# One more embedding table by one-hot product, one fewer by gather, in a DLRM tower

### Which function is being tuned?

```python
# ids: (512, 27) int32; tables: 27 of 1000 to 125000 rows x 128, float32; dense_ctx: (512, 16)
e = jnp.stack([tbl_0[ids[:, 0]], ..., tbl_26[ids[:, 26]]], axis=1)      # (512, 27, 128)
z = jnp.einsum('bfd,bgd->bfg', e, e)[:, tril_i, tril_j]                 # 351 dot products per sample
h = jnp.concatenate([z, dense_ctx], axis=1)                             # (512, 367)
h = jnp.maximum(h @ W_top1 + b_top1, 0.0)                               # 367 -> 512
h = jnp.maximum(h @ W_top2 + b_top2, 0.0)                               # 512 -> 256
y = h @ W_top3                                                          # 256 -> 1
```

### What does the change do?

Feature 18 (1250 rows, 10 chunks of 128) is looked up as the thirteenth table; 14 features are gathered, 56 gathers. In six of the thirteen tables ScalarE makes the last two one-hots and VectorE the rest. ET keeps the values of two samples for a feature side by side; TensorE's products read it with a stride of two elements, and the host orders the samples to match. Turn 9 comes ahead of the products, turn 10 ahead of those of tile 1, and the counts at which gathers are held back are others.

```diff
-LOOKED = [0, 3, 6, 9, 14, 17, 20, 21, 23, 24, 25, 26]
-GATHERED = [[1, 2, 4, 5], [7, 8, 10, 11], [12, 13, 15, 16], [18, 19, 22]]
+LOOKED = [0, 3, 6, 9, 14, 17, 20, 21, 23, 24, 25, 26, 18]
+GATHERED = [[1, 2, 4, 5], [7, 8, 10, 11], [12, 13, 15, 16], [19, 22]]
-CHUNKS = [8] * N_LOOK
+CHUNKS = [8] * (N_LOOK - 1) + [10]
+NEAR = 2
-COMPARED = [n - 1 for n in CHUNKS]
+TWO = (1, 4, 6, 8, 11, 12)
+COMPARED = [n - 2 if f in TWO else n - 1 for f, n in enumerate(CHUNKS)]
+FOUND_AT = [0, *accumulate(n - m for n, m in zip(CHUNKS, COMPARED))]
-ONEHOTS_BEFORE = {n: min(COMPARED_AT[N_LOOK], (7 * n - 18) // 3) for n in range(4, 40)}
-CHUNKS_BEFORE = {n: CHUNK_AT[N_LOOK] - 9 + 3 * (n - 40) for n in range(40, 43)}
-LAYERS_FROM = 52
-QUARTERS_BEFORE = {n: n - 42 if n < LAYERS_FROM else 3 * QUARTERS for n in range(43, LAYERS_FROM + 1)}
+ONEHOTS_BEFORE = {n: COMPARED_AT[(n - 3) // 3] + 1 + n % 3 * 2 for n in range(4, 42)}
+CHUNKS_BEFORE = {n: CHUNK_AT[N_LOOK] - 14 + 3 * (n - 42) for n in range(42, 47)}
+LAYERS_FROM = 51
+QUARTERS_BEFORE = {**{n: 2 * (n - 46) for n in range(47, LAYERS_FROM)}, LAYERS_FROM: 3 * QUARTERS}
...
-        ET = sb("ET", [P, batch, SLOTS])
+        ET = sb("ET", [P, batch // NEAR, SLOTS, NEAR])
...
-                        first = t * P + 64 * h + 2 * (r * STEPS + n)
-                        two = ET[:, first:first + 2, :]
+                        pair, place = divmod(r * STEPS + n, NEAR)
+                        first = (t * P + 64 * h) // NEAR + 2 * pair
+                        two = ET[:, first:first + 2, :, place]
...
             turn(8)
+            look_up(12)
+            turn(9)
             fill(3)
             products(0, 0)
...
-            turn(9)
+            turn(10)
             products(1, 0)
             products(1, 1)
             products(1, 2)
-            turn(10)
             turn(11)
...
             def last_onehot(f):
...
+                for c in range(COMPARED[f], CHUNKS[f]):
+                    act.activation(distance[:, c - COMPARED[f], :], ids_row[:, f % ROWS, :], ACT.Abs,
+                                   bias=vocab[:, VOCAB_AT[f] + c:VOCAB_AT[f] + c + 1], scale=-1.0).then_inc(distance_ready, 1)
+                for c in range(COMPARED[f], CHUNKS[f]):
+                    at = CHUNK_AT[f] + c
+                    act.wait_ge(distance_ready, FOUND_AT[f] + c - COMPARED[f] + 1)
+                    if at >= ONEHOTS:
+                        act.wait_ge(chunk_done, at - ONEHOTS + 1)
+                    act.activation(onehot[:, at % ONEHOTS, :], distance[:, c - COMPARED[f], :], ACT.Relu, bias=1.0,
+                                   scale=-1.0).then_inc(onehot_act, 1)
...
-                act.copy(ET[:, :, f], ps_l[f % 2][:, 0:batch]).then_inc(et_l, 1)
+                act.copy(ET[:, :, f, :], ps_l[f % 2][:, 0:batch].rearrange("d (q s) -> d q s", s=NEAR)).then_inc(et_l, 1)
```

More of the change, by code:

```diff
@@ L40 @@
 WARM = 8
-COMPARED = [n - 1 for n in CHUNKS]
+TWO = (1, 4, 6, 8, 11, 12)
+COMPARED = [n - 2 if f in TWO else n - 1 for f, n in enumerate(CHUNKS)]
+FOUND_AT = [0, *accumulate(n - m for n, m in zip(CHUNKS, COMPARED))]
 COMPARED_AT = [0, *accumulate(COMPARED)]
-VOCAB_AT = [0] * N_LOOK
+VOCAB_AT = [0] * (N_LOOK - 1) + [8]
 ONEHOTS = 10
@@ L113, in build @@
         ident = sb("ident", [P, P])
-        vocab_col = sb("vocab_col", [P, 8], I32)
-        vocab = sb("vocab", [P, 8])
+        vocab_col = sb("vocab_col", [P, 18], I32)
+        vocab = sb("vocab", [P, 18])
         ids_all = sb("ids_all", [P, TILES, FEATURES], I32)
@@ L123, in build @@
         onehot = sb("onehot", [P, ONEHOTS, batch], F32R)
-        distance = sb("distance", [P, batch], F16)
+        distance = sb("distance", [P, 2, batch], F16)
         X = sb("X", [P, 2, N_GATHER, D])
-        ET = sb("ET", [P, batch, SLOTS])
+        ET = sb("ET", [P, batch // NEAR, SLOTS, NEAR])
         Z = sb("Z", [P, TILES, len(k1) * P])
@@ L191, in load_row @@
                     sp.wait_ge(onehot_ready, COMPARED_AT[f - ROWS + 1])
-                    sp.wait_ge(onehot_act, f - ROWS + 1)
+                    sp.wait_ge(onehot_act, FOUND_AT[f - ROWS + 1])
                 sp.dma_start(ids_row[:, f % ROWS, :], ids_look[f, :, :]).then_inc(row_in[f % ROWS], DMA)
@@ L250, in _ @@
             pool.iota(vocab_col[:, 0:8], pattern=[[1, 8]], base=0, channel_multiplier=8).then_inc(numbered, 1)
+            pool.iota(vocab_col[:, 8:18], pattern=[[1, 10]], base=0, channel_multiplier=10).then_inc(numbered, 1)
             pool.wait_ge(ident_zero, 1)
@@ L293, in look_up @@
                     else:
-                        pe.wait_ge(onehot_act, f + 1)
+                        pe.wait_ge(onehot_act, FOUND_AT[f] + c - COMPARED[f] + 1)
                     pe.matmul(ps_l[f % 2][:, 0:batch], high[:, f % HIGHS, c, :], onehot[:, at % ONEHOTS, :],
@@ L479, in et_part @@
             at = N_LOOK + sum(len(x) for x in GATHERED[:g])
-            return ET[:, t * P:(t + 1) * P, at:at + size], ps_x[n % 2][:, 0:size, :].rearrange("d f p -> d p f")
+            return (ET[:, t * P // NEAR:(t + 1) * P // NEAR, at:at + size, :],
+                    ps_x[n % 2][:, 0:size, :].rearrange("d f (q s) -> d q f s", s=NEAR))
         def g_of(t, r):
@@ L597, in _ @@
             dve.memset(Z[:, :, n_in:len(k1) * P], 0.0).then_inc(edge_ready, 1)
-            dve.memset(ET[:, :, FEATURES:SLOTS], 0.0).then_inc(edge_ready, 1)
+            dve.memset(ET[:, :, FEATURES:SLOTS, :], 0.0).then_inc(edge_ready, 1)
             dve.wait_ge(vocab_ready, 1)
@@ L659, in last_onehot @@
             def last_onehot(f):
-                at = CHUNK_AT[f] + COMPARED[f]
-                number = VOCAB_AT[f] + COMPARED[f]
                 act.wait_ge(row_in[f % ROWS], (f // ROWS + 1) * DMA)
                 if f:
-                    act.wait_ge(onehot_act, f)
+                    act.wait_ge(onehot_act, FOUND_AT[f])
                 else:
                     act.wait_ge(vocab_ready, 1)
[L668 to L674, removed]
+                for c in range(COMPARED[f], CHUNKS[f]):
[8 more added lines that the diff above has]
+                                   scale=-1.0).then_inc(onehot_act, 1)
             def keep_looked_up(f):
                 act.wait_ge(chunk_done, CHUNK_AT[f + 1])
-                act.copy(ET[:, :, f], ps_l[f % 2][:, 0:batch]).then_inc(et_l, 1)
+                act.copy(ET[:, :, f, :], ps_l[f % 2][:, 0:batch].rearrange("d (q s) -> d q s", s=NEAR)).then_inc(et_l, 1)
             def keep_turned(n):
@@ L726, in _ @@
             act.dma_start(ids_row[:, 0, :], ids_look[0, :, :]).then_inc(row_in[0], DMA)
-            act.wait_ge(numbered, 1)
+            act.wait_ge(numbered, 2)
             act.copy(vocab[:, :], vocab_col[:, :]).then_inc(vocab_ready, 1)
@@ L768, in _ @@
             keep_looked_up(9)
+            keep_high(12)
             keep_turned(6)
@@ L772, in _ @@
             keep_turned(7)
+            last_onehot(12)
             keep_looked_up(11)
             keep_turned(8)
+            keep_looked_up(12)
+            keep_turned(9)
             keep_products(0, 1)
@@ L777, in _ @@
             pack(0)
-            keep_turned(9)
+            keep_turned(10)
             keep_products(1, 1)
-            keep_turned(10)
             keep_turned(11)
@@ L822 @@
     batch = ids.shape[0]
-    order = [32 * (2 * (p // 64) + p % 2) + p % 64 // 2 for p in range(P)]
+    order = [32 * (2 * (p // 64) + p % 4 // 2) + 2 * (p % 64 // 4) + p % 2 for p in range(P)]
     placed = ids.reshape(TILES, P, FEATURES)[:, order].reshape(batch, FEATURES)
```

### What did one profiled run look like?

How to read it: one execution, slowest core, us unless ns; L and a number is a source line. 1 busy time by engine, 2 the same in 40 slices (tenths; PEclk the granted TensorE clock), 3 DMA queues, 4 the chain that set the end, 5 groups by cost and what they waited for, 6 DMA issues and landing times.

```text
span 107.5 us, 2434 instructions
## 1 busy us (share of the span) xinstructions
PE 99.1 (92%) x936; PEld 80.4 (75%) x936; DVE 74.8 (70%) x157; ACT 62.2 (58%) x110; POOL 67.0 (62%) x74
## 2 busy tenths in 40 slices
PE   4959999999999998999999999499999977999992
PEld 4847888867676774767767999389888836999991
DVE  5689999999999999999995076808644141762131
ACT  5183999989789698697570545757550131373210
POOL 3478777787777878778787777777788840000000
PEclk9999999999999999999999999999999999999999
DMA  2899997968668497779311122222211110000000
GB/s 72 257 350 367 387 272 206 307 136 300 201 191 311 124 365 230 272 211 197 103 49 49 49 55 52 55 66 61 50 49 52 49 49 6 0 6 0 0 0 1
DMA packets 8621, 14.92 MB, mean 139 GB/s; under 512 B 3557, under 2 KB 4069, under 8 KB 8610
## 3 DMA queue, kind: packets, MB, share of 16 engines
q1 hardware_dynamic: 6546, 10.57, 29.6%
q0 software_dynamic: 1920, 3.94, 14.0%
q10 hardware_dynamic: 144, 0.26, 0.9%
HBM read 14.76 MB, written 0.00 MB: 137 GB/s over the span
## 4 chain that ended last, share of the span: by engine, by line
PE 62%; POOL 15%; issue 6%; DVE 6%; DMA 6%; ACT 1%; POOLq 1%; SPq 0%; DVEq 0%
PE ps_l L295 21%; PE ps_l L297 18%; POOL X L271 14%; PE ps_g L339 5%; DVE onehot L538 4%; PE ps_x L312 4%; DMA early<-in_tbl 4%; PE ps_l L379 3%; PE ps_x L379 2%; DMA X<-in_tbl,ids_all 2%; DVE low L519 2%; PE ps_x L396 2%; PE ps_l L339 2%; PE ps_l L396 2%; POOL space L270 1%
## 5 line engine op out<-in xcount | busy, mean ns | idle before, releaser
L271 POOL DMA_INDIRECT X<-in_tbl,ids_all x60 | 64.6, 1077 | 19.7 <-issue 13.0
L295 PE MATMUL ps_l<-onehot,high 128*128 128x512 f32 x96 | 40.2, 419 | 2.1 <-ACT high L656 1.3
L538 DVE TENSOR_SCALAR onehot<-ids_row,vocab 128x512 fp32r<-128x512 int32 x84 | 38.2, 502 | 1.2
L297 PE MATMUL ps_l<-onehot,low 128*128 128x512 f32 x96 | 38.7, 403 | 0.0
L295 PEld LDWEIGHTS ps_l<-onehot,high 128*128 128x128 f32 x96 | 18.7, 194 | 12.4 <-DVE onehot L538 4.5
L297 PEld LDWEIGHTS ps_l<-onehot,low 128*128 128x128 f32 x96 | 18.7, 195 | 2.1
L679 ACT COPY ET<-ps_l 128x512 f32<-128x512 f32 x12 | 13.2, 1097 | 4.8 <-PE ps_l L297 4.8
L519 DVE TENSOR_TENSOR low<-early,high 128x1024 fp32r<-128x1024 f32 x11 | 13.4, 1220 | 0.0
L650 ACT CAST high<-early 128x1024 fp32r<-128x1024 f32 x11 | 11.9, 1079 | 2.3 <-DMA early<-in_tbl 2.3
L312 PE MATMUL ps_x<-ident,X 128*128 128x128 f32 x60 | 9.4, 277 | 2.2 <-DMA X<-in_tbl,ids_all 2.2
L673 ACT ACTIVATE onehot<-distance 128x512 fp32r<-128x512 f16 x12 | 7.6, 633 | 5.6 <-PE ps_l L297 4.9
(11 more groups left out here) (58 smaller groups left out, 74.2 us busy)
## 6 DMA issues: line engine op xcount, KB each, us to landing
early<-in_tbl SPq DMA_DIRECT2D x11, 512.0 KB, 4.2
ids_row<-in_ids_look SPq DMA_DIRECT2D x11, 256.0 KB, 2.8
w<-in_W_top SPq DMA_DIRECT2D x4, 256.0 KB, 6.4
X<-in_tbl,ids_all POOLq DMA_INDIRECT x60, 3.6
early<-in_tbl SPq DMA_DIRECT2D x2, 256.0 KB, 3.8
ids_row<-in_ids_look ACTq DMA_DIRECT2D x1, 256.0 KB, 2.8
w<-in_W_top SPq DMA_DIRECT2D x1, 248.0 KB
ids_all<-in_ids SPq DMA_DIRECT2D x1, 54.0 KB, 3.0
```

Of the source, the lines that this page charges most:

```text
L271: pool.indirect_dma_start(out=X[:, t % 2, at, :], out_offset=None, in_=tables[f][:, :], in_offset=bass.IndirectOffsetOnAxis(ap=ids_all[:, ...
L295: pe.matmul(ps_l[f % 2][:, 0:batch], high[:, f % HIGHS, c, :], onehot[:, at % ONEHOTS, :], start=(c == 0), stop=False)
L297: pe.matmul(ps_l[f % 2][:, 0:batch], low[:, f % RING, c, :], onehot[:, at % ONEHOTS, :], start=False, stop=(c == CHUNKS[f] - 1)).then_inc( ...
L538: dve.tensor_scalar(onehot[:, at % ONEHOTS, :], ids_row[:, f % ROWS, :], vocab[:, VOCAB_AT[f] + c:VOCAB_AT[f] + c + 1], None, ALU.is_equal ...
```

### How long did it take before?

| what | value |
|---|---|
| time, median of 3 runs | 109.39 us (109.01 to 109.45) |
| profiled execution: time, span | 109.26 us, 107.5 us |
| busy: PE, DVE, ACT, POOL | 99.1, 74.8, 62.2, 67.0 us |
| POOL gathers (L271) | 60, 1077 ns each |
| DVE one-hots (L538) | 84, 502 ns each |
| ACT distance (L668) and one-hot (L673) | 12 each, 733 and 633 ns |
| ACT copy of a looked-up feature into ET (L679), 512 elements | 12, 1097 ns each |
| ACT copy of a table into high (L650), 1024 elements | 11, 1079 ns each |
| ACT copy of a turned group into ET (L684) | 14, 571 ns each |
| PE products (L339) | 512 instructions, 222 to 223 ns each, overlapped |

### What did the forecast say?

VectorE and TensorE were taken to share the limit up to 60 us, with TensorE setting the end. Terms +3.0 - 0.44 - 1.45 - 0.80 - 0.2 gave +0.1 us: 109.5 us, range 108.3 to 111.3.

### What happened to the run time?

The kernel now needs 0.76% more time.

The changed kernel takes 110.14 us (median of 10 runs, 110.02 to 110.72) against 109.47 us of the kernel before (10 runs): ratio 1.0076, 95% interval 1.0053 to 1.0099, slower by 0.67 us in the medians. The profiled execution took 110.18 us with a span of 108.4 us, 0.9 us more than the span before.

A forecast was written before the change was run, and what follows sets the result against it.

The forecast's parts named there:

- Gathers worth less than their issue: After the look-ups: gathers issue at 1.33 us each, but TensorE waits only 1.45 and 0.80 us; both waits go.
- The returns behind the look-ups: After the look-ups: turn 9 moved out 0.44, waits gone 1.45 and 0.80, smaller last turns and copy 0.2 us.
- The length of the look-up phase: Look-ups with turn 9 inside end 3.0 us later, at about 62.6; VectorE's added one-hots and longer subtraction are 2.9 us.
- the 2.6 us that I took as idle time: In the look-ups: TensorE hides about 2.6 of the added table's 4.7 us in 0.23 us idle per table.
- The read of ET at a stride of two: TensorE's products: no row showed reading ET at a stride of two; the sum gave it no term.
- ScalarE fits: In the look-ups: six more one-hots of 1.37 us and one more table fit if the 1.10 us ET copy shortens.
- The rival: ScalarE frees VectorE's pace; TensorE runs look-ups gapless, 46 us from 15.8, giving 108.7 us; no chance of its own.

### Why the prediction of no change held only nearly

I forecast 109.5 us, nearly no change, with a range of 108.3 to 111.3 and the largest single chance, 0.38, on slower by over 0.5%. Measured were 110.14 us, 0.67 us slower than before: inside the range, on the slower side.

**The main cause.** The thirteenth table costs 5.0 us, and all that came with it returns 4.3. A kernel with the new layout of ET and the new share of one-hots, but with feature 18 neither looked up nor gathered, took 105.11 us; the changed kernel takes 110.14. Against this price, leaving four gathers and their turning away was worth 2.9 us: with twelve tables, the new layout and the new share, the kernel took 108.01 us with feature 18 gathered and 105.11 without it. The new share of one-hots and the new layout together were worth 1.4 us, from about 109.4 to 108.01 with twelve tables and all 60 gathers. Sum: +5.0 - 2.9 - 1.4 = +0.7 us. The three steps lead from one kernel to the other, so the sum has to give the measured difference; what the runs show is the size of each. The kernel before, measured beside each set of runs, came out between 109.2 and 109.5 us, so a step is good to some 0.2 us. The change as a whole is slower because the table costs more than its gathers did, by 2.1 us, and the re-shared one-hots pay back only a part of that.

**Gathers worth less than their issue: right.** GpSimd needs 1.25 to 1.33 us to issue a gather, 5 us for four. I said that TensorE waited for them only 1.45 us at turn 11 (a turn is TensorE's transposing of one group of gathered rows; they count from 0 to 15) and 0.80 us at turn 15, and that TensorE would set the end once these waits were gone. In the changed kernel both waits are gone, and with feature 18 merely left out of the kernel before, the time fell by 3.2 us, not 5. The returns behind the look-ups were nearly as I counted them: 2.55 us from the first product on, against 2.9.

**The length of the look-up phase: the step that failed.** I put the end of the look-ups, with turn 9 inside them, 3.0 us after the end of turn 8 before. It came 3.6 us after it (63.07 against 59.48). Two sizes were wrong. VectorE ends 3.1 us later and not 2.9: I counted a one-hot at 0.47 us, its share of a block of seven, but blocks of six and seven show 0.39 us for one more. So five one-hots taken away give 1.97 us, and the thirteenth table, as a block of its own, takes 1.51 + 3.66 = 5.17, less the 0.08 us by which a subtraction starts ahead of the end of the block before it. TensorE adds the other 0.5 us: its two matmuls per chunk take 0.48 us (4.76 for ten), longer than one more one-hot of VectorE, so it falls behind inside the table. It works on the ten chunks for 4.76 us without a gap, against 3.87 us for eight, and starts turn 9 1.74 us after VectorE's last one-hot, where turn 8 came 1.24 us after it before. Of the 2.6 us that I took as idle time that TensorE could fill, 1.6 were filled: the table and turn 9 add 5.23 us of work and end 3.59 us later.

**The read of ET at a stride of two: a term that I left at nothing.** The products of one tile take 3.99 us in place of 3.87, 0.47 us over four tiles. With the old layout put back, all else as changed, the products of a tile took 3.88 us again and the kernel 109.96 us, 0.18 us less in the medians, which its scatter (109.57 to 110.98) does not tell from nothing or from 0.47. Against this cost the timelines show no return from the layout: ScalarE's copy into ET took 1.11 us again in place of 0.61, yet VectorE took the same 46.80 us from the second table's subtraction to the thirteenth's.

**ScalarE fits: right, but not because of the copy.** I expected its longer list of one-hots to fit once its copy into ET got shorter. The copy got shorter and the list fits; with one one-hot of each table on ScalarE the kernel took 112.11 us, so its six extra ones are worth 2.0 us. The condition was not needed, though: with the old layout, and the copy at 1.11 us, the list fitted as well.

**The rival** that I named, TensorE running without a gap through the look-ups and 108.7 us, did not come: VectorE works without a gap until 60.89 us, and TensorE still waits for its one-hots at the start of tables. With half of the thirteenth table's matmuls taken away, 2.3 us of work, the time fell by only 0.9 us.

**What stays open.** The second layer of tiles 0 and 1 took 0.37 us longer after the change, and with it VectorE's half of the first layer's output (h1T) started 0.49 us after that layer's matmuls ended by the trace and not 0.11. This shows in the changed kernel and in two of its variants, not in the third variant with thirteen tables (one one-hot of each on ScalarE), nor with twelve. So it is a part of the 5.0 us above whose cause is not shown. How much of the 0.67 us the new layout makes is not shown either: it lies between nothing and 0.47 us.

### What carries over to other kernels?

Before work moves from an engine that issues (gathers) to one that computes, price both sides by what the bottleneck waits: here four gathers of 1.25 us each were worth 2.9 us, and the table in their place cost 5.0. Measure a bundled change part by part, since one part can carry another: the re-shared one-hots and the new layout without the table made the kernel before 1.4 us faster. Read the cost of one more instruction from two blocks of different length, not from the mean of one. Where two profiled executions differ by half a microsecond, find where the difference starts before naming a cause: with the old layout put back it was there before the changed instruction first ran.

### What did the runs show of the hardware?

ScalarE's copy of 512 float32 values from PSUM into ET took 1.10 us when each value went to a place of its own 128 bytes from the next, and 0.61 us when two values lay side by side every 256 bytes. The Trainium skill, page "SBUF — State Buffer", in the section "Door 1: The DMA port swizzle", has 16-byte lines in SBUF that want at least two hits each for full bandwidth. The two copies agree with that: one hit per line before, two after.

By the same sentence TensorE's read of every other float32 value, two to a line, would cost nothing. The trace shows 3.99 us in place of 3.87 for the products of a tile, 3% more, and the measurement decides. With the old layout put back the products of a tile took 3.88 us.

I had not expected that speeding up the look-ups would speed up the gathers: with twelve tables, re-shared one-hots and the new layout GpSimd's last issue started at 84.92 us in place of 86.29, because the program holds gathers back by counts of one-hots.
